# Pacing GpSimd's indirect DMAs: finer waits on TensorE beside the experts, a small clear after each one elsewhere

### What is the reference?

```python
def _L0_ffn_ref(x, norm_scale, gate_w, gate_b, w1, b1, w2, b2):
    t = _rmsnorm(x, norm_scale)
    g = t @ gate_w.T + gate_b
    vals, idx = jax.lax.top_k(gf, K)                      # K = 4 of 32 experts
    w = jax.nn.softmax(vals, axis=-1)
    combine = jnp.zeros((T, E)).at[jnp.arange(T)[:, None], idx].add(w)
    h1 = jnp.einsum('th,efh->tef', tf, w1) + b1
    h = _swiglu(h1)
    out = jnp.einsum('tef,ehf->th', h * combine[:, :, None], w2) + combine @ b2
    return x + out.reshape(B, S, H)

x = x + 0.5 * _L0_ffn_ref(_layernorm(x), ...)
x = x + _L0_attn_ref(_layernorm(x), ...)
x = x + 0.5 * _L0_ffn_ref(_layernorm(x), ...)
```

### What does the change do?

Three things change in GpSimd's program, and nothing in the others. The waits of scatter 0, scatter 2 and gather 1 on steps of the routing and the attention are taken out. Behind each of these 192 indirect DMAs GpSimd clears a spare tile of 128 x 256 f32, each clear waiting for the one before it. In scatter 1, scatter 3, gather 0 and gather 2, where a wait on the experts' first matmul stood ahead of each tile (four DMAs, 1.5 steps), a wait on one of four counters of TensorE stands ahead of each DMA, and moves on by 0.4 of a step from one DMA to the next. Gather 3 has no clear and keeps its waits.

```diff
-H1_SLACK = 4
...
+        spread = sb("spread", [P, 256])
...
+        rested = sem("rested")
...
-            def keep_to_experts(f, c, t):
-                wait_count(pool, h1_done, f * NGF + c * NG + 3 * t // 2 - H1_SLACK if 3 * t // 2 > H1_SLACK else 0)
-
-            def keep_to_first_routing(t):
-                if t == 6:
-                    pool.wait_ge(logits_done, NRG + 1)
-                elif t == 8:
-                    pool.wait_ge(counted, 2)
-                elif t == 10:
-                    pool.wait_ge(w_ready, NE // 8)
-                elif t == 12:
-                    pool.wait_ge(w_ready, 3 * NE // 8)
-                elif t == 14:
-                    pool.wait_ge(b2_added, NRG)
-
-            def keep_to_attention(c, t):
-                if t in (8, 10, 12):
-                    pool.wait_ge(attn_done, c * NB + (2 if t == 8 else 4 if t == 10 else NB))
-                elif t == 14:
-                    pool.wait_ge(logits_done, (NCHUNK + c) * NRG + 2)
+            def keep_to_experts(f, c, i):
+
+                k, part = divmod(4 * i - 15, 10)
+                g0 = f * NGF + c * NG
+                if part >= 8:
+                    if k > 0:
+                        pool.wait_ge(h1_done, g0 + k)
+                elif part >= 3:
+                    if k > 2:
+                        pool.wait_ge(hid_turned, g0 + k - 2)
+                elif part >= 1:
+                    if k >= 0:
+                        pool.wait_ge(x_turned, g0 + k + 1)
+                elif k > 3:
+                    pool.wait_ge(y_done, g0 + k - 3)
+
+            rests = [0]
+
+            def rest():
+                wait_count(pool, rested, rests[0])
+                rests[0] += 1
+                g.memset(spread[:], 0.0).then_inc(rested, 1)
...
             def scatter(ph):
...
-                    if ph == 0:
-                        keep_to_first_routing(t)
-                    elif ph == NCHUNK:
-                        keep_to_attention(1, t)
-                    else:
-                        keep_to_experts(ph // NCHUNK, 0, t)
                     for k in range(TOPK):
+                        if c:
+                            keep_to_experts(ph // NCHUNK, 0, t * TOPK + k)
...
+                        if c == 0:
+                            rest()
...
             def gather(ph):
...
-                    if c == 0:
-                        keep_to_experts(ph // NCHUNK, 1, t)
-                    elif ph == 1:
-                        keep_to_attention(0, t)
-                    elif t == 4:
+                    if ph == NPHASE - 1 and t == 4:
                         pool.wait_ge(b2_added, 2 * NCHUNK * NRG - 2)
...
                     for k in range(TOPK):
+                        if c == 0:
+                            keep_to_experts(ph // NCHUNK, 1, t * TOPK + k)
...
+                        if ph == 1:
+                            rest()
```

### What did one profiled run look like?

One profiled execution on the slowest core, in us unless ns is written; L12 is line 12 of the kernel. 1 busy time (PEld: TensorE's weight loads), 2 busy tenths in 40 slices (PEclk: granted clock), 3 DMA queues, 4 the chain that ended last, 5 costly groups with the idle time before them and its releaser, 6 DMA issues.

```text
span 765.4 us, 12714 instructions
## 1 busy us (share of the span) xinstructions
PE 519.6 (68%) x3164; PEld 443.4 (58%) x3165; DVE 441.3 (58%) x1276; ACT 344.4 (45%) x760; POOL 520.4 (68%) x537
## 2 busy tenths in 40 slices
PE   3358936999879998684308760699987999860000
PEld 3354425999869998363305560599986999850000
DVE  6989223555537778486856782465554676671222
ACT  3544403566535655785307560356553565520000
POOL 3277777777367773677777777767736777367764
PEclk9999977999989999895558955799998999995555
DMA  7993114666446664111111111466544666432221
GB/s 298 398 398 152 49 51 135 199 193 200 142 144 198 202 198 149 54 50 46 48 52 49 52 53 51 131 197 203 191 149 137 197 205 199 144 97 68 66 62 51
DMA packets 54173, 108.27 MB, mean 141 GB/s; under 512 B 12560, under 2 KB 19952, under 8 KB 53232
## 3 DMA queue, kind: packets, MB, share of 16 engines
q1 hardware_dynamic: 37744, 74.13, 28.1%
q0 software_dynamic: 16384, 33.59, 15.4%
HBM read 51.00 MB, written 56.62 MB: 141 GB/s over the span
## 4 chain that ended last, share of the span: by engine, by line
PE 30%; POOL 14%; issue 14%; DVE 7%; ACT 3%; DMA 2%; POOLq 0%; DVEq 0%; ACTq 0%
POOL YG L494 14%; PE PS L1157 14%; PE PS L1166 8%; PE PS L1060 7%; DMA YG<-ys,row 2%; ACT swish L602 1%; DMA ys<-yrow 1%; DVE chosen L711 1%; DVE topi L705 1%; DVE nmax L932 1%; DVE X L906 1%; ACT hidT L566 0%; DVE top L701 0%; ACT yrow L562 0%; DVE st L652 0%
## 5 line engine op out<-in xcount | busy, mean ns | idle before, releaser
L494 POOL DMA_INDIRECT YG<-ys,row x256 | 255.2, 997 | 133.9 <-issue 130.2
L468 POOL DMA_INDIRECT xs<-U,row x256 | 258.1, 1008 | 103.7 <-issue 99.5
L1157 PE MATMUL PS<-W,xT 128*128 x768 | 188.6, 390 | 0.1
L1157 PEld LDWEIGHTS PS<-W,xT 128*128 128x128 f32 x768 | 142.3, 195 | 19.2 <-issue 2.8
L854 DVE TENSOR_SCALAR glulin<-PS 128x512 f32<-128x512 f32 x96 | 66.3, 691 | 139.4 <-PE PS L1157 138.9
L570 ACT ACTIVATE swish<-glulin 128x512 f32<-128x512 f32 x96 | 60.6, 631 | 139.0 <-DVE glulin L854 139.0
L1166 PEld LDWEIGHTS PS<-W,hidT 128*128 128x128 f32 x768 | 99.4, 191 | 18.7 <-issue 14.3
L1166 PE MATMUL PS<-W,hidT 128*128 x768 | 102.7, 277 | 10.0 <-ACT hidT L566 10.0
L1060 PE MATMUL PS<-ident,xrow 128*128 128x128 f32 x384 | 61.1, 287 | 49.3 <-DMA xrow<-xs 28.1
L558 ACT ACTIVATE xT<-PS 128x512 f32<-128x512 f32 x96 | 56.5, 589 | 57.4 <-PE PS L1060 56.3
L906 DVE SCALAR_TENSOR_TENSOR X<-YG,wtop,X 128x128 f32<-128x128 f32 x144 | 39.1, 343 | 72.5 <-DMA YG<-ys,row 72.5
(11 more groups left out here) (161 smaller groups left out, 642.6 us busy)
## 6 DMA issues: line engine op xcount, KB each, us to landing
xrow<-xs SPq DMA_DIRECT2D x96, 256.0 KB
ys<-yrow SPq DMA_DIRECT2D x96, 256.0 KB
xs<-YG SPq DMA_DIRECT2D x6, 2048.0 KB, 13.7
W<-in_w12T SPq DMA_DIRECT2D x1, 6144.0 KB, 32.7
xs<-U,row POOLq DMA_INDIRECT x256
YG<-ys,row POOLq DMA_INDIRECT x256
out<-X SPq DMA_DIRECT2D x8, 256.0 KB, 2.4
X<-in_x SPq DMA_DIRECT2D x4, 256.0 KB, 3.9
```

Of the source, the lines that this page charges most:

```text
L468: pool.indirect_dma_start(out=xs[c], out_offset=bass.IndirectOffsetOnAxis(ap=row[:, i:i + 1], axis=0), in_=U[:, (c * CT + t) * H:(c * CT + ...
L494: pool.indirect_dma_start(out=YG[:, t * TOPK + k, :], out_offset=None, in_=ys[c], in_offset=bass.IndirectOffsetOnAxis(ap=row[:, i:i + 1], ...
L1157: last = te.matmul(h1, xT[:, s, q * P:(q + 1) * P], W[:, bass.ds(es[q], 2 * H)], start=True, stop=True)
```

### How long did it take before?

| what | value |
|---|---|
| time, median of 3 runs | 765.23 us (764.9 to 768.26) |
| the profiled execution: its time, its span | 767.25 us, 765.4 us |
| PE busy | 519.6 us (68%) |
| PEld busy | 443.4 us (58%) |
| DVE busy | 441.3 us (58%) |
| ACT busy | 344.4 us (45%) |
| POOL busy | 520.4 us (68%), 537 instructions |
| mean granted TensorE clock | 0.847 of full speed |

### What did the forecast say?

The prediction took GpSimd itself to bound the kernel where the clears are put: 192 clears at 0.26 us each add 50 us, the finer pace and lost waits zero, making 815 us, with 8 chances in 10 for 775 to 845 us.

### What happened to the run time?

Slower: a run takes 4.1% more time than it did.

The changed kernel takes 798.64 us (median of 9 runs, 797.55 to 802.16) against 767.65 us for the kernel before (10 runs beside it, 764.9 to 769.21): slower, ratio 1.0414 (not exactly the quotient of the two medians) with a 95% interval of 1.0396 to 1.0433. The profiled execution has a span of 798.9 us against 765.4 us, 33.5 us more.

A forecast was written before the change was run, and what follows sets the result against it.

The forecast's parts named there:

- all three phases lie on the path: Scatter 0, gather 1 and scatter 2: TensorE waits on them, so all 192 DMAs with a clear delay the kernel.
- removing the old waits gives nothing: In scatter 0, gather 1 and scatter 2: the old waits hold almost nothing, so taking them out gives nothing back.
- the finer pace beside the experts costs about nothing: Beside the experts: a DMA every 1.4 us against 1.25 us needed; counted as zero, at worst a few us.
- The clear's own length: Clear behind each of 192 DMAs: about 0.31 us for 256 columns, 59 us in all if fully exposed.
- The part that hides: Between two DMAs: part of each clear may hide in 0.3 us of issue, leaving 0.26 us each, 50 us in all.
- The strongest way to the other side: Between two DMAs: clear wholly inside the 0.3 us issue gap, time stays at 765 us; within 0.5% given 0.09.

### Why was the prediction right, and which term was too large?

**The main cause.** The 192 clears make the kernel slower, because they stand in GpSimd's stream in three phases (the first scatter, and the gather and the scatter around the attention) in which the rest of the core waits for that stream. Each clear lengthens the gap from one DMA's end to the next one's start from 0.30 to 0.49 us. With the new pace and without the clears the kernel took 768.15 us (ratio 1.0, 0.9978 to 1.0022); with the clears and the old waits it took 803.01 us; both together took 798.64 us against 767.65 us. The mean granted clock of TensorE is a little lower too (0.836 against 0.847), but the stretches of the experts grew by only 1.43 and 1.12 us.

**That all three phases lie on the path: right.** The prediction read this from two rows in which TensorE stood idle for about 20 us before the first experts of a layer. In the second of them the row said only "issue" and did not name GpSimd, so that GpSimd was the cause there was inferred from the order of the work; the chain of waits of the changed kernel now shows it, from scatter to scatter to the load to the experts. The waits of 20.09 and 21.24 us in TensorE's timeline became 29.99 and 32.23 us. The stretch from the first scatter to the first layer's experts grew by 10.88 us, the one from the gather through the scatter around the attention to the second layer's experts by 20.57 us: 9.57 in the gather and 11.00 behind it. The experts' stretches grew by 1.43 and 1.12 us, the last gather by 0.13 us.

**That removing the old waits gives nothing: right.** The prediction's reason was that nearly all idle time of GpSimd before its DMAs is put down to issue. That is weaker than it looks, since the pauses of over 13 us ahead of the gathers stand under issue too. What shows it is the timeline of the kernel before: in the three phases every gap but one is at most 0.32 us, and the one of 1.79 us, in the gather, is still there with the waits gone (1.83 us). With the old waits gone, the new pace in place and no clears, the median gap was 0.31 us and the time did not move.

**That the finer pace beside the experts costs about nothing: right within the measurement.** It was argued from the pace, one DMA for each 0.4 of a 3.5 us step of the experts, which is 1.4 us, against the 1.25 us that a DMA needs. GpSimd did wait on TensorE there, and the second chunk's experts of the first layer still began 4.00 us after the last step's end, against 3.98 us before. In the four traces with the pace the first layer's experts took 189.3 to 191.7 us against 188.2 and 188.3 us in the two without it. That is a hint of 1 to 3.5 us which the times do not show. The second layer's experts give no such hint: 190.5 to 191.7 us with the pace, 190.0 and 191.6 us without it. And the trace of the pace without the clears shows why equal times do not prove a price of nothing: there the first layer's experts took 3.5 us more than before, and the stretch of the gather and the scatter around the attention took 4.2 us less, because its DMAs were that much shorter in sum. A price of a few us, which the prediction allowed, stays possible.

**The clear's own length: nearly right.** Estimated at 0.31 us from clears of 128 and 4096 columns, measured at 0.328 us.

**The part that hides: too small, and this is the term that was mis-sized.** The prediction let 0.05 us of each clear hide in the 0.30 us of issue and charged 0.26 us each, 50 us in all, which made 815 us. The trace shows 0.14 us hidden and 0.19 us added. Three widths of the clear, each with the new pace, fit one rule: the gap is the clear plus 0.16 us, and not under 0.30 us.

| columns of the clear | clear, us | median gap, us | time, us |
|---|---|---|---|
| no clear, new pace | - | 0.31 | 768.15 |
| 1 | 0.12 | 0.30 to 0.31 | 769.37 |
| 256 | 0.33 | 0.49 | 798.64 |
| 448 | 0.49 | 0.65 | 829.86 |

The mean gap grew by 0.186 us over the 3 x 63 gaps, 35 us. The DMAs themselves were 4 us shorter in sum in these phases: most take 0.95 us, a few take 1.1 to 2.6 us, and in the changed kernel's trace there were fewer of these, 10 over 1.1 us instead of 21. Whether the clears do that stays open: with clears of one column there were 21 again, with clears of 448 columns 12 and with the clears and the old waits 9, but with the new pace and no clears there were 12 as well. What makes them long was not tried. 35 less 4 is the 31 us of the two stretches. Of the nearly 19 us by which the 50 were too many, about 14 are the part that hides and 4 these shorter DMAs, which the prediction did not have.

**The strongest way to the other side,** a clear that fits wholly into the gap of issue, is what a clear of one column does: with it the kernel took 769.37 us, ratio 1.0011 (0.9986 to 1.0035). At 256 columns the clear is too long for it.

The Trainium skill says of such a DMA ("Perfetto Trace Analysis", section "DMA Instruction — SWDGE (GPSIMD)") that the sequencer is ready to decode the next instruction as soon as it has pushed one into the wait queue. The trace bears that out only in part: behind a clear the DMA follows after 0.16 us, but behind another DMA after 0.30 us, although that DMA's row leaves 0.96 us for running ahead. What the 0.30 us consist of, and what of them passes beside a clear, no run here shows. The same section of the Trainium skill says that the row of such a DMA ends when its descriptors are written and not when the data have moved; there the trace agrees, for the last scatter's row begins at 510.24 us and takes 0.96 us, while the chain of waits lets it land 2.25 us after its start.

### What carries over to other kernels?

When one engine issues a long string of DMAs back to back and another stands idle until the last has landed, whatever lengthens the gap between two of them is paid as often as there are DMAs; count the string first, then the price of one. Before pricing an extra instruction, look at the gap that the string already has: a short one fits into it for nothing (0.12 us into 0.30), a longer one pays only what sticks out (0.33 us paid 0.19), and past that the price was one to one (from 0.33 to 0.49 us of clear, 0.163 us for each DMA). A change with two parts in one queue is settled by running each alone.

### What did the runs show of the hardware?

GpSimd's clear of 128 partitions in f32 takes 0.12 us for 1 column, 0.204 us for 128, 0.328 us for 256, 0.489 us for 448 and 3.513 us for 4096. In the timelines the row of such a clear begins where the row of an indirect DMA ends, while the next DMA begins 0.30 us behind another one and 0.16 to 0.17 us behind a clear of 256 or 448 columns. A clear of one column (0.12 us) with a wait that has long been met cost nothing measurable between two indirect DMAs: 769.37 us, ratio 1.0011 (0.9986 to 1.0035).
